# Three short tiles of 128 tokens at the end of a mixture of experts

### Which function is being tuned?

```python
def _L0_ffn_ref(x, gate_w, gate_b, expert_bias, w1, b1, w2, b2):
    D_MODEL = 256
    D_FF = 1024
    NUM_EXPERTS = 8
    gate_logits = jnp.einsum('bsd,ed->bse', x, gate_w) + gate_b + expert_bias
    top_idx = jnp.argmax(gate_logits, axis=-1)
    out = jnp.zeros_like(x)
    for e in range(NUM_EXPERTS):
        mask = (top_idx == e)[..., None].astype(x.dtype)
        h = jax.nn.relu(jnp.einsum('bsd,df->bsf', x, w1[e]) + b1[e])
        y = jnp.einsum('bsf,fd->bsd', h, w2[e]) + b2[e]
        out = out + mask * y
    return out
...
x = x + ga * _L0_attn_ref(h, L0_attn_qkv_w, L0_attn_qkv_b, L0_attn_proj_w, L0_attn_proj_b)
h = _layernorm(x, axis=-1) * (1 + cb) + sb
x = x + gb * _L0_ffn_ref(h, L0_ffn_gate_w, L0_ffn_gate_b, L0_ffn_expert_bias, L0_ffn_w1, L0_ffn_b1, L0_ffn_w2, L0_ffn_b2)
```

### Which lines change?

The number of tiles stays 23, but the last three are computed with 128 tokens. An expert's rest of up to 128 tokens becomes an entry of a second kind, and the table lists first all entries with more than 128 tokens and then the rests; places are counted in blocks of 128 rows. In the short tiles every operation on rows, hidden values and outputs takes half the columns or half the passes; the weights and their splits are as before.

```diff
--- before.py
+++ after.py
@@ -33,6 +33,7 @@
 DEN = HEADS * N // P
 FT = 256
 NT = (B * N) // FT + E - 1
+HALVES = 3
 AHEAD = 2
 PIECES = 2
 RW = D + 2
@@ -1326,8 +1327,8 @@
-        rev, base_row, first, number = [row[:, a:b] for a, b in (
-            (0, E), (E, 2 * E), (2 * E, 2 * E + KS), (2 * E + KS, 2 * E + KS + NT))]
+        ends_at = np.cumsum([0, E, E, 2 * E * KS, NT, 2 * E]).tolist()
+        rev, base_row, first, number, begin = [row[:, a:b] for a, b in zip(ends_at, ends_at[1:])]

...
@@ -1576,19 +1579,28 @@
             settle(4)
 
             dve.wait_ge(totals, 1)
-            then(nc.vector.tensor_tensor(more[:], totals_out.unsqueeze(2).to_broadcast([P, E, KS]),
-                                         first.unsqueeze(1).to_broadcast([P, E, KS]), ALU.is_gt))
+            first_of = first.rearrange("p (a e k) -> p a e k", a=2, e=E)
+            for a in range(2):
+                ins = nc.vector.tensor_tensor(more[:, a, :, :], totals_out.unsqueeze(2).to_broadcast([P, E, KS]),
+                                              first_of[:, a, :, :], ALU.is_gt)
+            then(ins)
             then(nc.vector.reduce_sum(tiles[:], more[:], AX))
-            then(nc.vector.tensor_tensor_scan(end[:], ones[:, 0:E], tiles[:], 0.0, ALU.mult, ALU.add))
-            then(nc.vector.tensor_tensor(past[:, 0, :, :], end[:, 0:E - 1].unsqueeze(1).to_broadcast([P, NT, E - 1]),
-                                         number.unsqueeze(2).to_broadcast([P, NT, E - 1]), ALU.is_le))
+            then(nc.vector.tensor_sub(tiles[:, 1, :], tiles[:, 1, :], tiles[:, 0, :]))
+            each = tiles[:].rearrange("p a e -> p (a e)")
+            then(nc.vector.tensor_tensor_scan(end[:], ones[:, 0:2 * E], each, 0.0, ALU.mult, ALU.add))
+            nc.vector.tensor_tensor(past[:, 0, :, :], end[:, 0:2 * E - 1].unsqueeze(1).to_broadcast([P, NT, 2 * E - 1]),
+                                    number.unsqueeze(2).to_broadcast([P, NT, 2 * E - 1]), ALU.is_le)
+            then(nc.vector.tensor_sub(origin[:], end[:], each))
+            then(nc.vector.scalar_tensor_tensor(origin[:], origin[:], -2.0, begin, ALU.mult, ALU.add))
+            then(nc.vector.scalar_tensor_tensor(origin[:, E:2 * E], tiles[:, 0, :], 2.0, origin[:, E:2 * E],
+                                                ALU.mult, ALU.add))
+            then(nc.vector.tensor_sub(leap[:], origin[:, 1:2 * E], origin[:, 0:2 * E - 1]))
             then(nc.vector.tensor_mul(past[:, 1, :, :], past[:, 0, :, :],
-                                      tiles[:, 0:E - 1].unsqueeze(1).to_broadcast([P, NT, E - 1])))
+                                      leap[:].unsqueeze(1).to_broadcast([P, NT, 2 * E - 1])))
             then(nc.vector.reduce_sum(table[:], past[:], AX))
-            nc.vector.tensor_copy(g.which[:], table[:, 0, :])
-            then(nc.vector.tensor_sub(table[:, 1, :], number, table[:, 1, :]))
-            then(nc.vector.scalar_tensor_tensor(table[:, 1, :], table[:, 0, :], float(KS), table[:, 1, :],
-                                                ALU.mult, ALU.add))
+            then(nc.vector.scalar_tensor_tensor(table[:, 1, :], number, 2.0, table[:, 1, :], ALU.mult, ALU.add))
+            then(nc.vector.tensor_scalar(past[:, 0, :, 0], table[:, 0, :], float(E), -float(E), ALU.is_ge, ALU.mult))
+            nc.vector.tensor_tensor(g.which[:], table[:, 0, :], past[:, 0, :, 0], ALU.add)
             nc.vector.tensor_copy(g.blk[:], table[:, 1, :]).then_inc(small, 1)
 
         @block.tensor
@@ -1740,18 +1752,29 @@
         def there(k):
             return 0 <= k < NT
 
+        def parts(k):
+
+            return SUB if k < NT - HALVES else 1
+
+        def so_far(k):
+
+            return sum(parts(j) for j in range(k % 2, k + 1, 2))
+
+        def wide(k):
+            return slice(0, parts(k) * P)
+
         @block.sync
         def _(sp):
             sp.wait_ge(g.x2_in, 16 * (B + B * CHUNKS))
             sp.wait_ge(g.scattered, 16 * T)
             for k in range(NT):
                 par = k % 2
-                at = sp.value_load(g.blk[0:1, k:k + 1], min_val=0, max_val=g.hs.shape[0] // FT - 1)
+                at = sp.value_load(g.blk[0:1, k:k + 1], min_val=0, max_val=g.hs.shape[0] // P - SUB)
                 e = sp.value_load(g.which[0:1, k:k + 1], min_val=0, max_val=E - 1)
                 if k >= RING:
-                    sp.wait_ge(sent[par], 16 * SUB * (k - RING + 2 - par) // 2)
-                sp.dma_start(rows[k % RING], g.hs.rearrange("(k s p) d -> k p s d", s=SUB, p=P)[bass.ds(at, 1)]
-                             .rearrange("o p s d -> p (o s) d")).then_inc(in_rows[k % RING], 16)
+                    sp.wait_ge(sent[par], 16 * so_far(k - RING))
+                sp.dma_start(rows[k % RING][:, 0:parts(k), :], g.hs.rearrange("(k p) d -> k p d", p=P)
+                             [bass.ds(at, parts(k))].rearrange("s p d -> p s d")).then_inc(in_rows[k % RING], 16)
                 if k >= 1:
                     if k >= 3:
                         sp.wait_ge(w1_lo, PIECES * (k - 1))
@@ -1777,14 +1800,14 @@
                 pool.wait_ge(in_rows[k % RING], 16 * (k // RING + 1))
                 if k >= 2:
                     pool.wait_ge(y_ready, (k - 1))
-                for n in range(SUB):
+                for n in range(parts(k)):
                     nc.gpsimd.indirect_dma_start(tokens[k % 2][:, n, :], None, g.x2,
                                                  bass.IndirectOffsetOnAxis(numbers[k % RING][:, n, :], 0),
                                                  bounds_check=B * N - 1, oob_is_err=False).then_inc(fetched[k % 2], 16)
 
             def send(k):
                 pool.wait_ge(y_ready, k + 1)
-                for n in range(SUB):
+                for n in range(parts(k)):
                     nc.gpsimd.indirect_dma_start(out_rows, bass.IndirectOffsetOnAxis(numbers[k % RING][:, n, :], 0),
                                                  y[k % 2][:, n, :], None,
                                                  bounds_check=B * N - 1, oob_is_err=False).then_inc(sent[k % 2], 16)
@@ -1798,7 +1821,7 @@
                         fetch(k + 1)
             send(NT - 1)
             for par in range(2):
-                pool.wait_ge(sent[par], 16 * SUB * ((NT + 1 - par) // 2))
+                pool.wait_ge(sent[par], 16 * so_far(NT - 1 - (NT - 1 - par) % 2))
 
         @block.scalar
         def _(act):
@@ -1819,7 +1842,7 @@
 
             def copy_turned(k):
                 act.wait_ge(turned, k + 1)
-                nc.scalar.copy(hT[k % 2][0], pst[k % 2][:]).then_inc(hT_hi, 1)
+                nc.scalar.copy(hT[k % 2][0][:, :, wide(k)], pst[k % 2][:, :, wide(k)]).then_inc(hT_hi, 1)
 
             copy_turned(0)
             first_weights(1)
@@ -1833,7 +1856,7 @@
                         act.wait_ge(layer2, k)
                     for out in (hid, hid_part[0]) if p < BY_ACT else (hid,):
                         for f in (2 * p, 2 * p + 1):
-                            last = nc.scalar.activation(out[:, f, :], psh[p][:, f % 2, :], ACT.Relu,
+                            last = nc.scalar.activation(out[:, f, wide(k)], psh[p][:, f % 2, wide(k)], ACT.Relu,
                                                         bias=b1[par][:, f:f + 1])
                     last.then_inc(hidden, 1)
                 if there(k + 1):
@@ -1846,8 +1869,8 @@
         def _(dve):
             def low_rows(k):
                 dve.wait_ge(hT_hi, k + 1)
-                nc.vector.tensor_tensor(hT[k % 2][1], pst[k % 2][:], hT[k % 2][0].bitcast(F32), ALU.subtract
-                                        ).then_inc(hT_lo, 1)
+                nc.vector.tensor_tensor(hT[k % 2][1][:, :, wide(k)], pst[k % 2][:, :, wide(k)],
+                                        hT[k % 2][0][:, :, wide(k)].bitcast(F32), ALU.subtract).then_inc(hT_lo, 1)
 
             def low_weights(k):
                 w = w2[k % 2] if k else g.w2_first
@@ -1858,18 +1881,19 @@
 
             def finish(k):
 
-                par = k % 2
+                par, some = k % 2, slice(0, parts(k))
                 dve.wait_ge(in_b2[par], 16 * (k // 2 + 1))
                 dve.wait_ge(layer2, k + 1)
                 if k >= 2:
-                    dve.wait_ge(sent[par], 16 * SUB * (k // 2))
-                nc.vector.tensor_add(y[par], psy[par][:], b2[par][:].unsqueeze(1).to_broadcast([P, SUB, D])
+                    dve.wait_ge(sent[par], 16 * so_far(k - 2))
+                nc.vector.tensor_add(y[par][:, some, :], psy[par][:, some, :],
+                                     b2[par][:].unsqueeze(1).to_broadcast([P, parts(k), D])
                                      ).then_inc(summed, 1)
                 dve.wait_ge(summed, k + 1)
-                dve.wait_ge(fetched[par], 16 * SUB * (k // 2 + 1))
-                nc.vector.tensor_mul(y[par], y[par], tokens[par][:, :, D:2 * D]).then_inc(gated, 1)
+                dve.wait_ge(fetched[par], 16 * so_far(k))
```

(30 more changed lines are left out.)

### What does the profiler show before the change?

How to read it: one execution, slowest core, us unless ns; L and a number is a source line. 1 busy time by engine, 2 the same in 40 slices (tenths; PEclk the granted TensorE clock), 3 DMA queues, 4 the chain that set the end, 5 groups by cost and what they waited for, 6 DMA issues and landing times. The chain is left out here.

```text
span 1918.2 us, 38667 instructions
## 1 busy us (share of the span) xinstructions
PE 1810.2 (94%) x15410; PEld 908.2 (47%) x15410; DVE 1663.7 (87%) x1797; ACT 1419.5 (74%) x2642; POOL 573.8 (30%) x412
## 2 busy tenths in 40 slices
PE   7976999999999999999999999999999984999996
PEld 4542333333333333333333333333333374999996
DVE  6769699999999999999999999999996574888885
ACT  1330688888888888888888888888888631877774
POOL 1115311151225115113311621421182025344442
PEclk8985699999999999999999999999999985999998
DMA  5765011241141233115114211511114553888872
GB/s 192 231 158 130 1 71 47 70 90 47 47 102 60 68 65 75 47 65 97 63 53 77 62 58 60 108 53 47 48 50 159 180 186 114 270 273 265 266 239 61
DMA packets 143428, 208.84 MB, mean 109 GB/s; under 512 B 42954, under 2 KB 88557, under 8 KB 141456
## 3 DMA queue, kind: packets, MB, share of 16 engines
q1 hardware_dynamic: 130992, 179.18, 32.4%
q0 software_dynamic: 7904, 18.80, 3.6%
q10 hardware_dynamic: 4352, 8.39, 1.2%
HBM read 123.15 MB, written 73.45 MB: 102 GB/s over the span
## 5 line engine op out<-in xcount | busy, mean ns | idle before, releaser
L1244 DVE TENSOR_REDUCE att_mx<-att_PM 128x2 f32<-128x1024 f32 x1024 | 1245.5, 1225 | 77.8 <-PE att_PM L1101 71.1
L1212 ACT ACTIVATE att_probs<-att_PS 128x512 f32<-128x512 f32 x2048 | 1112.6, 596 | 197.9 <-PE att_PS L1088 160.1
L1134 PE MATMUL att_PV<-att_probs,att_VU 128*32 128x256 f32 x8192 | 659.2, 394 | 7.7 <-ACT keep_sums L1233 6.2
L1088 PE MATMUL att_PS<-att_QE,K 50*128 50x512 f32 x2048 | 537.2, 500 | 2.0 <-ACT att_probs L1212 1.8
L1101 PE MATMUL att_PM<-K,QM 50*128 50x512 f32 x2048 | 441.1, 415 | 21.9 <-DVE att_mx L1244 15.0
L1088 PEld LDWEIGHTS att_PS<-att_QE,K 50*128 50x128 f32 x2048 | 204.0, 185 | 436.7 <-ACT att_probs L1212 413.7
L1134 PEld LDWEIGHTS att_PV<-att_probs,att_VU 128*32 128x32 f32 x8192 | 163.0, 108 | 371.1 <-issue 205.4
L978 POOL CAST att_mh<-att_m 128x16 fp32r<-128x16 f32 x32 | 6.3, 198 | 814.5 <-DVE att_m L1251 814.5
L1101 PEld LDWEIGHTS att_PM<-K,QM 50*128 50x128 f32 x2048 | 207.4, 192 | 44.4 <-DVE att_mx L1244 36.5
L575 POOL TENSOR_TENSOR QM<-QS,QM 16x1024 fp32r<-16x1024 f32 x62 | 146.6, 2365 | 8.5 <-POOL QM L994 6.1
L566 POOL TENSOR_TENSOR K<-KS,K 16x4096 fp32r<-16x4096 f32 x14 | 125.2, 8942 | 1.8 <-POOL K L1005 1.3
(11 more groups left out here) (212 smaller groups left out, 1645.0 us busy)
## 6 DMA issues: line engine op xcount, KB each, us to landing
H<-in_w SPq DMA_DIRECT2D x44, 1024.0 KB
routed_rows<-att_filling SPq DMA_DIRECT2D x32, 1088.0 KB, 4.3
att_QE<-QM SPq DMA_DIRECT2D x32, 512.0 KB, 3.0
QS<-qkT SPq DMA_DIRECT2D x186, 64.0 KB, 2.4
KS<-qkT SPq DMA_DIRECT2D x42, 256.0 KB, 9.1
qkT<-KS ACTq DMA_DIRECT2D x16, 512.0 KB, 5.3
all_X<-routed_rows SPq DMA_DIRECT2D x23, 258.0 KB
all_X<-in_x SPq DMA_DIRECT2D x4, 1024.0 KB, 9.9
```

The costliest lines, as they stand in the source:

```text
L1088: nc.tensor.matmul(PS[score_bank(i)][:], K[r % BODY // CHUNKS][rows, ab, kt * P:(kt + 1) * P], QE[r % 2][rows, ab, :], start=True, stop=Tr ...
L1134: last = nc.tensor.matmul(PV[32 * h:32 * h + VW, cols], VU[r // CHUNKS % 2][:, j, h, :], probs[:, j % SLOTS, h, cols], start=j == 0 and ha ...
L1212: nc.scalar.activation(probs[:, kt % SLOTS, h, :], PS[score_bank(i)][:], ACT.Exp).then_inc(exps, 1)
L1244: nc.vector.reduce_max(mx[:, r % 2, at:at + 2, kc], PM[bank][:], AX).then_inc(maxima, 1)
```

### What were the times without the change?

| | |
|---|---|
| median of 3 runs | 1914.36 us (1913.94 to 1916.68) |
| the profiled execution, its time and span | 1919.9 us, 1918.2 us |
| busy: TensorE, VectorE, ScalarE, GpSimd | 1810.2, 1663.7, 1419.5, 573.8 us |
| TensorE in the 40 slices of the span | 9 tenths or more in nearly all; the experts are the last six and a half |
| the table of tiles: last operation ends | 1612.8 us |
| SyncE reads the first entry of the table, after the scatter | 1618.7 us |
| last TensorE instruction ends | about 1903.8 us |

### Faster or slower?

The edit saved 0.64% of the run time.

The changed kernel took 1900.18 us (median of 6 runs, 1895.70 to 1903.62) and the kernel before 1914.15 us in its six (1908.92 to 1916.86). The medians differ by 14.0 us. The ratio on record is 0.9936, with a 95% interval from 0.9920 to 0.9952, which is 12 us, between 9 and 15.

A forecast was written before the change was run, and what follows sets the result against it. The prediction took TensorE to bound the experts: 3 x 3.1 - 1.2 = 8 us from three short tiles plus 2.2 at the end made 10 us, so 1904, stated as 1905 us, between 1899 and 1918.

The forecast's parts named there:

- Layer 2 gives 2.9 us a tile: Last three tiles: layer 2 keeps 256 moving columns but drops from 48 matmuls to 24, saving 2.9 us a tile.
- Layer 1 gives nothing: Last three tiles: 48 matmuls stay, moving columns halve to 128, but a weight load of about 107 ns becomes exposed.
- Narrow fp32r matmuls might fall to four cycles per column, 213 ns: Rival in layer 1 with 128 columns: grows 4.8 us a tile, about 1918 us; slower overall was given 0.13.
- If the weight load is cheaper than read: Rival: layer 1 shrinks too, VectorE and loads set the pace near 1900 us; no chance of its own given.
- VectorE, ScalarE and the loads of weights take 1.2 us of the gain back: Tiles 20 and 21: VectorE needs some 8 us, ScalarE close behind; perhaps half a microsecond lost, yet 1.2 subtracted.
- A short tile saves 3.1 us: Each of the last three tiles: TensorE needs about 8.7 us instead of 11.8, counted as 3 x 3.1 - 1.2.
- The end gives 2.2 us: After the last tile: three VectorE operations halve and one of two sends goes, 0.9 + 1.3 us on the chain.
- The longer table hides behind the scatter: Ahead of the experts: the longer table still ends before the scatter does, so no time was counted for it.
- The chain runs through TensorE alone: In the experts: TensorE bounds a 256-token tile, 5.8 us in layer 2 and 5.9 in layer 1 with turning rows.

### Why was the prediction right, and by how much it was short?

The prediction gave 1905 us, between 1899 and 1918, and a gain of 9.4; measured were 1900.18 us, close to the fast end of that range, and a gain of 14.0 by the medians, with an interval of 9 to 15 by the ratio. The main cause of the gain is that layer 2 runs half its matmuls in the last three tiles: with only those 72 matmuls put back, the three tiles took 33.1 us instead of 24.8, 8.3 us of a gain of 13.7 in the profiled executions. The mechanism was right and its terms were too small: 10.2 us by the sum, 13.0 in the traces.

- **Layer 2 gives 2.9 us a tile.** Right. It went from 5.8 us to 2.8 in the first two of the three tiles, and its matmuls keep 256 moving columns, 0.12 us each. In the last tile it went from 6.2 us, 0.25 of them idle, to 2.8.
- **Layer 1 gives nothing, since loading 128 weight columns takes about 107 ns.** Right in the mechanism, and nearly in the size. The 48 matmuls took 5.31 us with 128 moving columns against 5.45 to 5.75 with 256; put back to 256, they cost 0.7 us over the three tiles. They also took 5.34 us with 192 moving columns, and 2.89 us with 128 moving columns but only 64 weight columns. That is 111 ns with 128 weight columns and 60 ns with 64, so the weight columns set the pace.
- By the Trainium skill, page "TensorE: Matmul & The Clock Gate", section "LDWEIGHTS (loading the stationary operand)", a load takes the number of weight columns divided by 1.2, in nanoseconds. An estimate from it is 107 ns for 128 columns and 53 ns for 64. By that rule the trace agrees, within 4 and 7 ns. The section "Back-to-back issue gap" of the same page gives about 81 ns for load and matmul pairs with 128 moving columns. In fp32r the runs here show 111 ns, and the measurement decides.
- **Narrow fp32r matmuls might fall to four cycles per column, 213 ns.** This rival, which would have put the time at about 1918 us, did not occur: 111 ns at the full clock with 192, 128 and 64 moving columns.
- **If the weight load is cheaper than read, layer 1 shrinks too and the time is near 1900 us.** The time came out there, but not by this way: layer 1 shrank by 0.7 us in all. The number alone would have confirmed the wrong mechanism.
- **VectorE, ScalarE and the loads of weights take 1.2 us of the gain back in the first two short tiles.** Wrong. This is the first term that was mis-sized; it measured nothing. (The prediction named half a microsecond and did not say how it came to 1.2.) VectorE was busy 8.0 of 8.4 us as foreseen (some 8), but it was never waited for; TensorE was busy in the whole of both tiles. The loads of weights fitted too, with three short tiles; with seven, late loads made single tiles take up to 9.2 us. Only when a third of layer 1's matmuls was left out, and the weights were issued earlier, did VectorE set the pace, at 7.6 and 7.8 us a tile.
- **A short tile saves 3.1 us.** It saved 3.5: on the mean 3.1 in layer 2, 0.2 in layer 1 and 0.1 in turning rows. Three tiles gave 10.4 us where the sum had 8.
- **The end gives 2.2 us.** Right: 2.6 in the two profiled executions, and 2.2 between a run whose last tile has 256 tokens and the changed kernel. The halved operations and the send gave 0.8 and 1.3 us, where the prediction had 0.9 and 1.3.
- **The longer table hides behind the scatter.** Right: with the new table and no short tile the kernel took 1913.64 us, a ratio of 0.9997.
- **The chain runs through TensorE alone.** Not quite: in the last tile of the kernel before it leaves TensorE from 1893.5 to 1900.1 us for ScalarE's relus and VectorE's low parts. It hardly matters here, since TensorE had other matmuls to do meanwhile and stood only 0.25 us.

The three tiles and the end give 13.0 us of the 13.7 seen in the traces from the first read of the table on. The other 0.7 us comes from late loads of weights in two full tiles of the kernel before; a run with the new table and no short tile lacked them, and against it the changed kernel gains 12.9. Each kernel's own runs scatter by several microseconds, so that the median gain of 14.0 us agrees with this but would not decide a microsecond.

### What carries over to other kernels?

Before a tile is made smaller, ask for each matmul which operand shrinks. Where each fp32r matmul loads 128 weight columns, halving its 256 moving columns gained almost nothing (5.31 us for 48, where they had taken 5.45 to 5.75); dropping half the matmuls, or half the weight columns, gained about half. When tiles get shorter than the loads need, look at what stands ahead of the load in its queue: a wait for a small buffer (here a bias of 1 KB a partition) held back 1 MB of weights. With four such buffers instead of two the seven short tiles took 58.5 us in the trace instead of 60.2, and with a third of layer 1's matmuls left out a tile of 10.6 us took 7.8.

When the sizes of tiles are fixed ahead of the data, count the worst case with every entry that the table forces in: here an empty first expert takes a full tile, three short tiles fit every routing and four do not.

### What did the hardware show that was not expected?

- With 64 moving columns in layer 1, TensorE kept issuing a matmul every 0.11 us with no gap, and yet the granted clock went from 1.00 to 0.50 about 4 us after that tile began; the tile took 11.5 us where the next one, with 192 columns and granted 1.00, took 8.4. One execution shows it; that the narrow columns are the cause is likely but was not tried again. In all 13 traces, 22 tiles each after the first, the clock fell below 1.00 nowhere else but in the last two tiles of the run that the next point describes.
- After TensorE had stood 2.1 us for late weights, in the run with two of layer 1's three products, the granted clock was 0.85 on the mean of that tile and 0.57 from 1877.9 to 1881.7 us. A late load there cost more than its wait: of 10.6 us, 2.1 were idle, and 18 matmuls of layer 2 that followed took 3.81 us, where the same 18 took 2.32 with the weights in time. A stand does not always bring this: one full tile with 1.5 us idle kept 1.00.
- The changed kernel has little time in hand: ScalarE began to split the first weights of tile 22 at 1866.34 us of its trace, 5.2 us after their load was issued, and loads of that kind took 4.9 to 6.3 us in the chains of these runs, once 10.3, which made a full tile take 14.0 us.
